# Whitening residual on one core: five engine programs with and without a loop over groups

## The chip, the cores and the metric

One Trainium2 chip, one of its cores. The time is the device time of one execution in microseconds (us). Each of the five engines of the core has its own program and its own queue: TensorE (PE in the profile, its weight loads PEld), VectorE (DVE), ScalarE (ACT), GpSimd (POOL) and SyncE (SP), which issues the data transfers. They meet at semaphores only.

## The reference

The input `x` is 32 x 128 x 56 x 56 in float32. It is group-normalised (32 groups of 4 channels, per sample), then whitened: the 128 channels form 16 groups of 8, and for each group the 8 x 8 covariance over all samples and pixels is taken, plus 0.0001 on the diagonal; its inverse square root multiplies the centred values. A weight and a bias per channel follow, and the input is added.

```
y   = (x - mean) / sqrt(var + 1e-5)          # per sample, 4 channels
cov = yc yc^T / M + 1e-4 I                   # 8 x 8, for each of 16 groups, M = 32*56*56
out = x + (cov^(-1/2) yc) * weight + bias
```

## The kernel before, in words

One group of 8 channels is 256 rows of 3136 pixels (32 samples by 8 channels), held as two tiles of 128 partitions (`TILES = 2`). There are 16 groups (`GROUPS`), and the kernel is a software pipeline over them: step i works on parts of the groups i + 1, i, i - 1 and i - 2 at once. Three slots (`RING = 3`) of `x_ring` and `hl_ring` hold groups in flight.

For one group, in order of time:

- SyncE loads the two tiles of x (`load`, L310), three groups ahead, and stores the two tiles of the result (L344).
- VectorE takes the statistics of the rows (`row_stats`, L422, 14 pieces). `stats_rows` to `stats_scale` (L425 to L467) turn them into the multiplier `y_mul` and the addend `y_add`, with two small products of TensorE and one root of ScalarE in between. L466 writes `y_add`, once per group, and releases GpSimd.
- GpSimd (`split`, L352 to L376) writes the normalised y in half precision to `hl_ring` (L363) and in float32 back to `x_ring` (L367), eight pieces of 784 pixels each. VectorE subtracts the one from the other to get the low part (`low_part`, L476, 14 pieces of 392 pixels), and GpSimd does the last piece itself (L371).
- TensorE turns 13 blocks (`turn`, L673), ScalarE copies each from PSUM to `hl_t` (`copy_turned`, L587), and TensorE adds its products up to the Gram matrix in `ps_gram` (`gram`, product at L653).
- A chain of 21 short steps ("hops") computes the inverse root of the covariance by eight polynomial iterations on 8 x 8 matrices: TensorE multiplies (`hop`), ScalarE or VectorE reads the result from PSUM (`read_hop` on both, L608 and L513), TensorE goes on. Its last hop makes the matrices `a_hi` and `a_lo`.
- TensorE applies them in 14 chunks of 448 pixels, three products each (`apply`), and ScalarE writes each chunk to `out_buf` (`finish`, L601).

The order within a step is written out by hand: a step has 28 half slots (`HALF_SLOTS`), and tables such as `APPLY_AT`, `QUAD_AT`, `HOP_AT`, `FINISH_AT` and `COPY_AT` say in which half slot of which step each piece of work of a group is issued. An entry of 28 or more falls into a later step. Each engine walks the same half slots and issues its own share; the semaphores carry the counts. With an integer group number a wait has a constant value; inside the loop the group number is a register expression, and the wait values are computed at run time.

Each engine's program calls `pipeline` (L288). It writes out the steps up to 3, then runs a loop (`eng.Fori`, L294) of three trips over a body of three steps, 4 to 12, so that the slot of the ring is a constant within the body, and then writes out the steps 13 to 18 (`FULL_LO = 4`, `FULL_HI = 13`, `LAST = 18`). Each engine has its own loop and its own branch; there is no barrier between engines in it.

Of the kernel before, what the change touches and what calls it, by code (L numbers as in the profile page):

```python
# [40 lines left out]
GROUPS = C // CG  # L41
# [3 lines left out]
RING = 3  # L45
# [98 lines left out]
def zca_residual(nc: bass.Bass, x: bass.AP, weight: bass.AP, bias: bass.AP, const: bass.AP, out: bass.AP):  # L144
    with ExitStack() as ctx:
# [94 lines left out]
        def k_(name, rows=P):  # L240
            lo, hi = COLS[name]
            return cst[0:rows, lo:hi]
# [19 lines left out]
        def wait_apart(eng, semaphore, value):  # L262


            eng.wait_ge(semaphore, value)
            eng.sem_inc(passed, 1)

        def out_tile(g, s):


            if isinstance(g, int) and g == GROUPS - 1:
                return x_ring[:, (g + 1) % RING, s, :]
            return out_buf[:, s, :]
# [6 lines left out]
        def in_step(lo, i, hi=GROUPS):  # L280

            return not isinstance(i, int) or lo <= i < hi
# [2 lines left out]

            return [(k, a // HALF_SLOTS) for k, a in enumerate(places) if a % HALF_SLOTS == j]

        def pipeline(eng, step, first, loop_lo, loop_hi, last):  # L288

            for i in range(first, loop_lo):
                step(i, i % RING, (i + 1) // RING)
            with eng.Fori(0, (loop_hi - loop_lo) // RING) as trip:  # L294
                for u in range(RING):
                    step(trip * RING + (loop_lo + u), (loop_lo + u) % RING, trip + (loop_lo + u + 1) // RING)
            for i in range(loop_hi, last + 1):
                step(i, i % RING, (i + 1) // RING)


        FULL_LO, FULL_HI = 4, 4 + RING * 3
        LAST = GROUPS + 2
        assert FULL_HI + 1 <= GROUPS

        block = ctx.enter_context(nc.Block())

        @block.sync
        def _(sp):
            def load(g, slot, s):
                sp.dma_start(x_ring[:, slot, s, :], x_dram[g, s]).then_inc(x_landed[slot][s], 16)  # L310

            def store_halves(g, s):

                n = APPLY_CHUNKS // TILES
                for lo, hi in ((0, n // 2 + 1), (n // 2 + 1, n)):
                    px = slice(lo * APPLY, hi * APPLY)
                    sp.wait_ge(out_ready, APPLY_CHUNKS * g + n * s + hi)
                    sp.dma_start(out_dram[g, s, :, :, px], out_tile(g, s)[:, px]).then_inc(out_stored[s], 16)

            for s in range(TILES):  # L320
                load(0, 0, s)
            sp.dma_start(cst[:], const).then_inc(const_landed, 16)
            with nc.allow_non_contiguous_dma(reason="256 channel scalars, once"):
                sp.dma_start(wb8[:, 0, :], weight.rearrange("(g j) o -> j (g o)", j=CG)).then_inc(const_landed, 16)
                sp.dma_start(wb8[:, 1, :], bias.rearrange("(g j) o -> j (g o)", j=CG)).then_inc(const_landed, 16)
            for g in range(1, RING):
                for s in range(TILES):
                    load(g, g, s)

            def step(i, slot, visit):  # L330
                for s in range(TILES):
                    if in_step(0, i, GROUPS - RING):

                        if s == TILES - 1:
                            wait_apart(sp, l_pool_ready, i + 1)
                        sp.wait_ge(l_ready, LOWS * i + min(LOW_TILE * (s + 1), LOWS))
                        load(i + RING, slot, s)
                    if in_step(2, i, GROUPS + 2):

                        if isinstance(i, int) and i - 2 == GROUPS - 1 and s == TILES - 1:  # L340
                            store_halves(i - 2, s)
                        else:
                            sp.wait_ge(out_ready, APPLY_CHUNKS * (i - 2) + APPLY_CHUNKS // TILES * (s + 1))
                            sp.dma_start(out_dram[i - 2, s], out_tile(i - 2, s)).then_inc(out_stored[s], 16)  # L344

            pipeline(sp, step, 0, FULL_LO, FULL_HI, LAST)
            for s in range(TILES):
                sp.wait_ge(out_stored[s], 16 * GROUPS + (16 if s == TILES - 1 else 0))

        @block.gpsimd  # L350
        def _(pool):
            def split(g, slot):  # L352

                wait_apart(pool, stat_step, STAT_OPS * (g + 1))
                for a in range(SPLITS + 1):

                    if a < SPLITS:
                        if a % (SPLITS // TILES) == 0 and (not isinstance(g, int) or g >= RING):

                            tiles = a // (SPLITS // TILES) + 1  # L360
                            wait_apart(pool, applied, APPLY_CHUNKS * (g - RING) + APPLY_CHUNKS // TILES * tiles)
                        y, h, by, plus = piece(slot, a)
                        nc.gpsimd.tensor_scalar(h, y, by, plus, ALU.mult, ALU.add).then_inc(h_ready, 1)  # L363
                    if a > 0:
                        y, h, by, plus = piece(slot, a - 1)
                        wait_apart(pool, h_ready, SPLITS * g + a)
                        nc.gpsimd.tensor_scalar(y, y, by, plus, ALU.mult, ALU.add).then_inc(y_ready, 1)  # L367
                    if a == SPLITS:

                        wait_apart(pool, y_ready, SPLITS * (g + 1))  # L370
                        nc.gpsimd.tensor_tensor(hl_ring[:, slot, TILES - 1, HW - POOL_LOW:, 0], y, h,  # L371
                                                ALU.subtract).then_inc(l_pool_ready, 1)
                    if a < MEAN_OPS:
                        mean_of_channels(g, slot, a)
                    if a == MEAN_OPS and in_step(0, g - 1):
                        tail_begin(g - 1, (slot - 1) % RING)  # L376

            def piece(slot, a):
                s, b = divmod(a, SPLITS // TILES)
                px = slice(b * SPLIT, (b + 1) * SPLIT)  # L380
                return (x_ring[:, slot, s, px], hl_ring[:, slot, s, px, 1],
                        y_mul[:, slot, s:s + 1], y_add[:, slot, s:s + 1])

            def mean_of_channels(g, slot, a):

                if a > 0:
                    wait_apart(pool, mean_step, MEAN_OPS * g + a)
                if a == 0:
                    ins = nc.gpsimd.tensor_tensor(dr[:], dev[:, slot], y_mul[:, slot], ALU.mult)
                if a == 1:  # L390
                    ins = nc.gpsimd.tensor_tensor(drs[:], dr[:, 0:1], dr[:, 1:2], ALU.add)
                if a == 2:
                    ins = nc.gpsimd.tensor_scalar(e_dr[:, slot], k_("e16"), drs[:, 0:1], None, ALU.mult)
                ins.then_inc(mean_step, 1)

            def tail_begin(g, slot):

                nc.gpsimd.tensor_copy(wb_g[:, slot],
                                      wb[:, bass.ds(g, 1), :].rearrange("p a b -> p (a b)")).then_inc(pool_tail, 1)
                wait_apart(pool, pool_tail, POOL_OPS * g + 1)  # L400
                nc.gpsimd.tensor_scalar(rw[:, slot], y_mul[:, slot], wb_g[:, slot, 1:2], None,
                                        ALU.mult).then_inc(pool_tail, 1)

            pool.wait_ge(wb_ready, 1)
            pool.wait_ge(const_landed, 48)

            def step(i, slot, visit):
                if in_step(0, i):
                    split(i, slot)
                elif in_step(0, i - 1):  # L410
                    tail_begin(i - 1, (slot - 1) % RING)

            pipeline(pool, step, -1, FULL_LO, FULL_HI, LAST)

        @block.vector
        def _(dve):
# [133 lines left out]
            def step(i, slot, visit):  # L550
                for j in range(HALF_SLOTS):
# [14 lines left out]
                    for k, back in due(STAT_DVE_AT, j):  # L566
                        if in_step(0, i + 1 - back):
                            (stats_rows, stats_mean, stats_var, stats_reciprocal, stats_heron,
                             stats_scale)[k](i + 1 - back, (slot + 1 - back) % RING)

            pipeline(dve, step, -1, FULL_LO, FULL_HI, LAST)

        @block.scalar
        def _(act):
# [70 lines left out]
                        if in_step(0, i - back):  # L645
                            copy_turned(i - back, (slot - back) % RING, q)

            pipeline(act, step, -1, FULL_LO, FULL_HI, LAST)

        @block.tensor  # L650
        def _(pe):
# [129 lines left out]
                        if in_step(0, i - back):  # L781
                            gram(i - back, QUADS - 1)

            pipeline(pe, step, -1, FULL_LO, FULL_HI, LAST)


_INS = ["x", "L0_conv_weight", "L0_conv_bias"]
# [24 lines left out]
```

## Time and profile before

| | us |
|---|---|
| three timed runs | 564.15, 544.78, 560.07 |
| their median | 560.07 |
| the profiled execution, own time | 543.21 |
| its span, first to last instruction | 541.4 |

The mean granted clock of TensorE in the profiled execution was 0.908 of full speed. The profile is of one execution. Times in its rows are microseconds from the start of the span. A row of the windows gives a stretch, its length, the busy time of each engine with the count of its instructions, TensorE's granted clock as a share of 2.4 GHz, the busy share of the DMA engines and GB/s. A row of the timeline gives start, busy time, engine, line, operation, output and inputs, count, and in brackets the idle time of the engine before it with what ended that. "issue" means that no semaphore event or other instruction accounts for the time.

### The profile page before, as it was taken

What the parts mean: (1) busy time and instruction counts of PE and PEld (TensorE: products, weight loads), DVE (VectorE), ACT (ScalarE), POOL (GpSimd) and SP (SyncE); (2) the same over time, 40 slices, a digit from 0 to 9 for tenths busy, and PEclk for the clock granted to TensorE, in tenths of its full rate; (3) what the DMA queues carried; (4) which work ended last, traced back from release to release, by engine and by line L of the source; (5) the groups of instructions that cost most, each with busy time, mean ns of one, the idle gap of its engine ahead of it and who ended that gap; (6) DMA issues with size and microseconds to landing.
All of it is one profiled execution on the core that took longest, in us unless ns stands there. A gap on an engine that the chain in (4) does not pass through costs nothing.

```text
span 541.4 us, 13595 instructions
## 1 busy us (share of the span) xinstructions
PE 432.5 (80%) x4578; PEld 288.3 (53%) x4578; DVE 376.7 (70%) x963; ACT 295.1 (54%) x689; POOL 379.1 (70%) x356
## 2 busy tenths in 40 slices
PE   0147589989989898849898975989898889899880
PEld 0136476655656565517565643656565657565330
DVE  1578867887798989727798854689899789563010
ACT  0013125664757575616767562666666576667471
POOL 0098958988497979791798979098989779792000
PEclk9999656996999999959999896999999999899577
DMA  8999555594969696944969593696969535264747
GB/s 192 224 220 221 129 120 120 125 313 107 283 177 282 195 285 200 279 152 105 294 177 293 170 289 109 159 314 153 312 168 317 131 84 135 55 150 119 178 110 249
DMA packets 9844, 104.12 MB, mean 192 GB/s; under 512 B 1328, under 2 KB 1328, under 8 KB 1712
## 3 DMA queue, kind: packets, MB, share of 16 engines
q1 hardware_dynamic: 9776, 103.22, 71.0%
q8 instruction: 42, 0.69, 0.6%
q14 instruction: 26, 0.21, 0.1%
HBM read 51.84 MB, written 51.38 MB: 191 GB/s over the span
## 4 chain that ended last, share of the span: by engine, by line
PE 53%; DVE 16%; issue 12%; DMA 8%; POOL 4%; ACT 4%; POOLq 0%; ACTq 0%; SPq 0%; DVEq 0%
PE ps_apply L653 18%; PE ps_turn L673 15%; PE ps_small L653 11%; DVE hl_ring L476 7%; PE ps_gram L653 7%; DMA out_dram<-out_buf 5%; DVE bn L422 5%; DMA x_ring<-in_x_dram 3%; POOL hl_ring L363 3%; PE ps_stat L653 2%; ACT x_ring L601 1%; POOL x_ring L367 1%; DVE pp L506 1%; ACT out_buf L601 1%; ACT a_hi L624 1%
## 5 line engine op out<-in xcount | busy, mean ns | idle before, releaser
L363 POOL TENSOR_SCALAR hl_ring<-x_ring,y_mul,y_add 128x784 f16<-128x784 f32 x128 | 175.3, 1369 | 105.3 <-DVE y_add L466 105.3
L476 DVE TENSOR_TENSOR hl_ring<-x_ring,hl_ring 128x392 f16<-128x392 f32 x224 | 175.4, 805 | 9.2 <-POOL x_ring L367 9.0
L601 ACT ACTIVATE out_buf<-ps_apply,fin_add,fin_mul 128x448 f32<-128x448 f32 x210 | 151.3, 720 | 17.5 <-PE ps_apply L653 16.3
L367 POOL TENSOR_SCALAR x_ring<-x_ring,y_mul,y_add 128x784 f32<-128x784 f32 x128 | 157.8, 1235 | 0.0
L673 PE MATMUL ps_turn<-cst,hl_ring 128*128 128x128 f32 (+1 forms) x800 | 142.3, 303 | 14.2 <-DVE hl_ring L476 14.2
L653 PE MATMUL ps_apply<-hl_ring,a_hi 128*128 128x448 f16 x448 | 134.5, 383 | 20.2 <-issue 15.1
L587 ACT COPY hl_t<-ps_turn 128x512 f32<-128x512 f32 (+1 forms) x208 | 116.2, 560 | 52.7 <-PE ps_turn L673 32.1
L422 DVE BATCH_NORM_STATS2 bn<-x_ring 128x6 f32<-128x448 f32 x224 | 130.2, 608 | 16.0 <-DMA x_ring<-in_x_dram 16.0
L673 PEld LDWEIGHTS ps_turn<-cst,hl_ring 128*128 128x128 f32 (+1 forms) x800 | 96.5, 151 | 31.2 <-DVE hl_ring L476 16.2
L653 PE MATMUL ps_gram<-hl_t 128*128 128x64 f16 (+1 forms) x1600 | 88.4, 199 | 7.3 <-ACT hl_t L587 6.7
L653 PEld LDWEIGHTS ps_gram<-hl_t 128*128 128x128 f16 (+1 forms) x1600 | 79.8, 102 | 22.0 <-ACT hl_t L587 17.9
L653 PE MATMUL ps_apply<-hl_ring,a_lo 128*128 128x448 f16 x224 | 84.9, 379 | 0.0
L608 ACT COPY yuz<-ps_small 8x24 f32<-8x24 f32 (+1 forms) x128 | 21.2, 166 | 104.9 <-PE ps_small L653 104.9
L653 PEld LDWEIGHTS ps_apply<-hl_ring,a_hi 128*128 128x128 f16 x448 | 29.8, 104 | 30.6 <-issue 19.7
L653 PEld LDWEIGHTS ps_small<-pp,yuz 8*8 8x8 f32 x224 | 11.0, 83 | 65.3 <-issue 65.3
L513 DVE SCALAR_TENSOR_TENSOR pp<-ps_small,cst 8x16 f32<-8x16 f32 x112 | 17.7, 158 | 33.6 <-PE ps_small L653 32.5
L653 PE MATMUL ps_small<-pp,yuz 8*8 8x8 f32 x224 | 22.0, 168 | 20.0 <-DVE pp L506 12.6
L653 PEld LDWEIGHTS ps_apply<-hl_ring,a_lo 128*128 128x128 f16 x224 | 22.6, 101 | 25.6 <-issue 5.0
L371 POOL TENSOR_TENSOR hl_ring<-x_ring,hl_ring 128x784 f16<-128x784 f32 x16 | 31.8, 1990 | 2.9 <-POOL x_ring L367 2.9
L653 PE MATMUL ps_small<-yuz,pp 8*8 8x8 f32 x480 | 30.0, 165 | 0.4 <-DVE pp L513 0.4
L653 PE MATMUL ps_small<-yuz 8*8 8x8 f32 x448 | 27.6, 166 | 2.9 <-ACT yuz L608 2.4
L577 ACT ACTIVATE root<-vareps 128x2 f32<-128x2 f32 x16 | 3.3, 204 | 35.7 <-DVE vareps L446 35.7
(68 smaller groups left out, 288.6 us busy)
## 6 DMA issues: line engine op xcount, KB each, us to landing
x_ring<-in_x_dram SPq DMA_DIRECT2D x32, 1568.0 KB, 11.7
out_dram<-out_buf SPq DMA_DIRECT2D x30, 1568.0 KB, 10.1
out_dram<-x_ring SPq DMA_DIRECT2D x1, 1568.0 KB, 11.2
out_dram<-x_ring SPq DMA_DIRECT2D x1, 896.0 KB, 10.2
out_dram<-x_ring SPq DMA_DIRECT2D x1, 672.0 KB, 11.0
cst<-const_dram SPq DMA_DIRECT2D x1, 444.0 KB
wb<-in_L_conv_weight_dram SPq DMA_DIRECT2D x1, 0.5 KB
wb<-in_L_conv_bias_dram SPq DMA_DIRECT2D x1, 0.5 KB
```

The lines of the kernel that those rows point to most:

```text
L363: nc.gpsimd.tensor_scalar(h, y, by, plus, ALU.mult, ALU.add).then_inc(h_ready, 1)
L367: nc.gpsimd.tensor_scalar(y, y, by, plus, ALU.mult, ALU.add).then_inc(y_ready, 1)
L371: nc.gpsimd.tensor_tensor(hl_ring[:, slot, TILES - 1, HW - POOL_LOW:, 0], y, h, ALU.subtract).then_inc(l_pool_ready, 1)
L422: nc.vector.bn_stats(bn[:, s, b, :], x_ring[:, slot, s, b * BN:(b + 1) * BN]).then_inc(bn_done, 1)
L476: nc.vector.tensor_tensor(hl[:, :, 0], x_ring[:, slot, s, px], hl[:, :, 1], ALU.subtract).then_inc(l_ready, 1)
L506: nc.vector.scalar_tensor_tensor(out=pp[:].rearrange("p (a b) -> p a b", a=2), in0=y2, scalar=POLY[0][1], in1=ai[:, 0:2 * CG].rearrange("p ...
L513: nc.vector.scalar_tensor_tensor(out=pp[:], in0=s_mm, scalar=POLY[it][1], in1=ai[:, 2 * CG * it:2 * CG * (it + 1)], op0=ALU.mult, op1=ALU. ...
L587: nc.scalar.copy(dst, ps_turn[0:rows, q % 2, 0:cols]).then_inc(turn_copied, 1)
L601: nc.scalar.activation(out_tile(g, s)[:, b * APPLY:(b + 1) * APPLY], ps_apply[:, bank, 0:APPLY], ACT.Identity, bias=fin_add[:, slot, s:s + 1],
L608: nc.scalar.copy(dst, src).then_inc(solve_read, 1)
L653: return nc.tensor.matmul(out_, lhsT, rhs, start=start, stop=stop, skip_group_check=True)
L673: ins = nc.tensor.transpose(ps_turn[0:n, q % 2, b * P:(b + 1) * P], words, k_("ident"))
```

## The change

`pipeline` loses the loop and the engine argument. It walks all steps from the first to the last with integer group numbers, so each of the five programs is one straight text in the same order, with the same buffers and the same waits, whose values are now all constants. The places where code asks `isinstance(g, int)` take the integer branch in every step.

```diff
-        def pipeline(eng, step, first, loop_lo, loop_hi, last):
-            for i in range(first, loop_lo):
+        def pipeline(step, first, last):
+            for i in range(first, last + 1):
                 step(i, i % RING, (i + 1) // RING)
-            with eng.Fori(0, (loop_hi - loop_lo) // RING) as trip:
-                for u in range(RING):
-                    step(trip * RING + (loop_lo + u), (loop_lo + u) % RING, trip + (loop_lo + u + 1) // RING)
-            for i in range(loop_hi, last + 1):
-                step(i, i % RING, (i + 1) // RING)
-        FULL_LO, FULL_HI = 4, 4 + RING * 3
         LAST = GROUPS + 2
-        assert FULL_HI + 1 <= GROUPS
...
-            pipeline(sp, step, 0, FULL_LO, FULL_HI, LAST)
+            pipeline(step, 0, LAST)
...
-            pipeline(pool, step, -1, FULL_LO, FULL_HI, LAST)
+            pipeline(step, -1, LAST)
```

The calls of the vector, scalar and tensor programs change like that of `pool`.

## Rows read from the trace of the kernel before

**Rows 1.** The page, part 1: engine, busy us, share of the span, instructions.

```profile
PE 432.5 (80%) x4578; PEld 288.3 (53%) x4578; DVE 376.7 (70%) x963; ACT 295.1 (54%) x689; POOL 379.1 (70%) x356
```

**Rows 2.** Windows, one per group: us, PE PEld DVE ACT POOL busy, PEclk, DMA, GB/s.

```profile
110.14:141.84 31.70, 28.75 (x288) 18.79 (x287) 23.75 (x60) 18.41 (x44) 23.00 (x22) 0.84 0.75 220
141.84:168.79 26.95, 24.83 (x289) 16.72 (x288) 23.92 (x61) 18.29 (x44) 23.74 (x22) 1.00 0.81 217
...
195.82:222.77 26.95, 24.78 (x289) 16.69 (x288) 24.03 (x61) 18.34 (x44) 23.76 (x22) 1.00 0.84 242
222.77:260.14 37.37, 27.15 (x289) 17.53 (x288) 21.37 (x60) 18.55 (x44) 22.03 (x22) 0.82 0.61 175
...
287.18:316.15 28.97, 26.49 (x289) 17.61 (x288) 22.77 (x60) 18.55 (x44) 24.62 (x22) 0.94 0.80 235
316.15:352.39 36.24, 27.08 (x289) 17.54 (x288) 21.89 (x60) 18.55 (x44) 22.52 (x22) 0.86 0.61 174
352.39:379.41 27.02, 24.86 (x289) 16.73 (x288) 23.86 (x60) 18.33 (x44) 23.99 (x22) 1.00 0.82 234
...
406.47:436.25 29.78, 26.21 (x288) 17.47 (x287) 23.54 (x61) 18.08 (x44) 23.11 (x22) 0.94 0.69 200
436.25:464.56 28.31, 24.99 (x288) 16.65 (x287) 23.97 (x60) 17.93 (x44) 23.98 (x22) 1.00 0.48 115
```

**Rows 3.** Timeline around 228 and 322 us, TensorE and ScalarE.

```profile
227.92 0.41 PE L653 MATMUL ps_gram<-hl_t 128*128 128x64 f16 x8 [0.18 <-ACT hl_t L587]
236.63 0.93 PE L653 MATMUL ps_apply<-hl_ring,a_hi 128*128 128x448 f16 x2 [8.29 <-issue]
238.92 0.37 ACT L587 COPY hl_t<-ps_turn 64x256 f32<-64x256 f32 x1 [10.43 <-issue]
...
328.50 0.92 PE L653 MATMUL ps_apply<-hl_ring,a_hi 128*128 128x448 f16 x2 [6.77 <-issue]
331.25 0.37 ACT L587 COPY hl_t<-ps_turn 64x256 f32<-64x256 f32 x1 [9.37 <-issue]
```

**Rows 4.** Timeline of TensorE at the same place of an ordinary group.

```profile
200.98 0.41 PE L653 MATMUL ps_gram<-hl_t 128*128 128x64 f16 x8 [0.18 <-ACT hl_t L587]
201.23 0.56 PE L653 MATMUL ps_apply<-hl_ring,a_hi 128*128 128x448 f16 x2
```

**Rows 5.** The chain that ended last, around 228 us: start, us, what.

```profile
228.49 6.14 issue
234.63 0.07 ACTq L294
...
234.77 4.15 issue
```

**Rows 6.** Windows during and after the two pauses, columns as in rows 2.

```profile
229.90:236.60 6.70, 0.00 (x0) 0.00 (x0) 0.00 (x0) 0.00 (x0) 6.49 (x10) 0.50 0.90 301
236.60:243.60 7.00, 5.56 (x25) 2.61 (x25) 3.01 (x10) 2.47 (x5) 6.92 (x6) 0.50 0.04 12
325.50:328.50 3.00, 0.00 (x1) 0.01 (x1) 0.00 (x0) 0.00 (x0) 2.79 (x5) 0.50 0.98 353
328.50:335.70 7.20, 5.32 (x25) 2.60 (x25) 3.60 (x10) 2.47 (x5) 7.20 (x8) 0.50 0.08 27
```

**Rows 7.** Timeline of TensorE in the step from 436.25 to 464.56.

```profile
463.87 0.16 PE L653 MATMUL ps_small<-tz,yuz 8*8 8x8 f32 x1 [1.13 <-issue]
```

**Rows 8.** Timeline of VectorE and GpSimd in the step from 406.47 to 436.25.

```profile
427.83 3.06 DVE L476 TENSOR_TENSOR hl_ring<-x_ring,hl_ring 128x392 f16<-128x392 f32 x2
...
428.50 1.95 POOL L371 TENSOR_TENSOR hl_ring<-x_ring,hl_ring 128x784 f16<-128x784 f32 x1 [0.18 <-POOL x_ring L367]
```

**Rows 9.** The page, part 5: VectorE's subtractions over the whole span.

```profile
L476 DVE TENSOR_TENSOR hl_ring<-x_ring,hl_ring 128x392 f16<-128x392 f32 x224 | 175.4, 805 | 9.2 <-POOL x_ring L367 9.0
```

**Rows 10.** DMA queues, from 141.84 to 406.47 and from 406.47 to the end.

```profile
q8 instruction: 25, 0.41, 0.7%
...
q8 instruction: 10, 0.16, 0.5%
```

More of the change, by code:

```diff
@@ L569, in step @@
                              stats_scale)[k](i + 1 - back, (slot + 1 - back) % RING)
-            pipeline(dve, step, -1, FULL_LO, FULL_HI, LAST)
+            pipeline(step, -1, LAST)
         @block.scalar
@@ L646, in step @@
                             copy_turned(i - back, (slot - back) % RING, q)
-            pipeline(act, step, -1, FULL_LO, FULL_HI, LAST)
+            pipeline(step, -1, LAST)
         @block.tensor
@@ L782, in step @@
                             gram(i - back, QUADS - 1)
-            pipeline(pe, step, -1, FULL_LO, FULL_HI, LAST)
+            pipeline(step, -1, LAST)
 _INS = ["x", "L0_conv_weight", "L0_conv_bias"]
```

## The prediction

> **What bounds the kernel now.** I read the page's busy shares first. No engine is full over the span: TensorE's matmuls are busy for 80% of it and GpSimd for 70% [rows 1]. An average says nothing about where the rest goes, so the second view cuts the span into one stretch per group, from one start of VectorE's last statistic (L466, once per group) to the next [rows 2]. The reader is to see two kinds of stretch. Ordinary ones at full TensorE clock (granted 1.00, the 2.4 GHz level) last 26.95, 26.95 and 27.02 us (three of five such rows), with TensorE busy 24.8, VectorE 23.9 and GpSimd 23.9 of them: the step is a ring of mutual waits with three engines nearly full, and TensorE is the tightest. Two stretches stand out at 37.37 us (222.77 to 260.14) and 36.24 us (316.15 to 352.39). They hold the same instructions (289 and 288 on TensorE, 44 on ScalarE) at a lower mean clock and a DMA share of 0.61 instead of 0.83. So something stops the core there, and these are the places where the loop of three groups turns back (three trips, thus two turns).
>
> The third view is the timeline at the two turns [rows 3]. After the Gram products at 227.92 TensorE does nothing until 236.63, an idle of 8.29 us put down to "issue", that is, to no semaphore; ScalarE stands for 10.43 us until 238.92 in the same way. At the second turn the figures are 6.77 us (TensorE, until 328.50) and 9.37 us (ScalarE, until 331.25). At the same place of an ordinary group TensorE goes from its Gram products at 200.98 to the next apply product at 201.23 [rows 4]. The chain of waits names the place: ScalarE's last activation ends at 228.49, then 6.14 us of issue, then its queue executes something of L294, which is the loop statement, then 4.15 us of issue again before the copy [rows 5]. Two pauses in a row on ScalarE, and one on TensorE, with the data ready: the engines wait for their program, not for each other.
>
> **What the change removes.** It removes the turn-backs: two per engine. VectorE, GpSimd and SyncE branch as well, but TensorE and ScalarE carry the long idle times, and everything else follows them within the step. The price is read best from the whole stretch, since a stall is partly absorbed by slack and partly paid again in clock. The first turn: 37.37 less an ordinary 27.0 is 10.4 us. The second: 36.24 less 27.0 is 9.2 us. Together 19.6 us [rows 2]. The pieces agree: TensorE idle 8.3 us at the first turn, and after it the granted clock stays at 0.50 (1.2 GHz) for 7.0 us from 236.60, while TensorE works [rows 3, 6]; seven microseconds at half rate cost at most 3.5, and 8.3 + 3.5 = 11.8 is above the 10.4 found, the rest having been slack. At the second turn 6.8 + half of 7.2 = 10.4 against 9.2 found. The fall of the clock begins during the idle time (0.50 already from 229.90 to 236.60, in which TensorE did nothing), so it goes with the stall and is not a second gain to be added.
>
> A price that only a page states speaks against the change: the Trainium skill, "Advanced Engine Details and Errata", Control Flow Timing, puts a compare-and-branch at about 108 ns. By that the two turns would be worth 0.2 us and the time would stay. The idle of 8.29 and 6.77 us in the timeline disagrees, so the sum doesn't go by it. The Trainium skill, "Runtime: NRT & Kernel Launch", Instruction fetch mechanics, says that prefetch is sequential and that a taken branch outside the held pages stalls until the page has come by DMA. The rows show a stall of that kind, and in both the DMA engines are over 0.90 busy with data while the engines stand [rows 6].
>
> **What is late next.** With the stalls gone a turn becomes an ordinary step of 27.0 us. The DMA engines then get no rest (after both turns their share is 0.04 to 0.08 for 7 us [rows 6]), but ordinary neighbours run back to back at a share of 0.81 to 0.84 without growing, so the transfers hold that rate. I expect TensorE's own sequence to set the step, as it does in the neighbours.
>
> **What the change adds.** Wait values that were computed in registers within the loop become constants, and instructions for this go from all five queues. That might gain. The flat steps that already exist tell the price from both sides. The one at full clock outside the loop (436.25 to 464.56) took 28.31 us against 27.0 in the loop, with 24.99 us TensorE busy against 24.8 to 24.9 [rows 2], so nothing was gained. It holds one pause of TensorE that has no semaphore either, 1.13 us before 463.87 [rows 7]; 28.31 - 1.13 = 27.2, an ordinary step. Bounds over the nine looped steps: a gain of at most TensorE's whole idle time, 27.0 - 24.85 = 2.15 us each, 19 us; a loss of at most what the two flat full steps at 406.47 and 436.25 had over 27.0, 2.8 and 1.3 us, mean 2.05, over nine steps 18 us. I take zero, the value of 27.2 against 27.0 with its pause taken out, the nearest row. The other flat step (29.78 us) ran at mean clock 0.94 and had two VectorE subtractions that took 3.06 us together while GpSimd ran its own 1.95 us subtraction [rows 8]. A subtraction takes VectorE 805 ns on the average [rows 9], so this cost some 1.5 us; it is a matter of phase, which can arise in either kernel.
>
> Program loading is the other thing that could be added. Instruction transfers of 16 KB (queue 8) number 25 in the 264.63 us of the nine looped steps, 0.41 MB, and 10 in the 134.9 us behind the loop [rows 10]. So the looped steps fetch their program anew each time, once per 10.6 us, and the flat text fetches no more. I cost this at zero; the cover is that each page comes during the work on the page before, and if that is gone a page costs what the step at 436.25 lost, 1.3 us.
>
> **Sum.** The profiled execution took 543.21 us (span 541.4 and 1.8 around it). Less 10.4 and 9.2 gives 523.6. The three timed runs were 544.78, 560.07 and 564.15; the profiled one is thus near the fastest, and the median of all four executions is (544.78 + 560.07)/2 = 552.4. The state of an execution (how much half clock it draws) will vary after the change as before, so the time that I name is the middle: 552.4 - 19.6 = 532.8 us. As a ratio, 523.6/543.2 = 0.964.
>
> **The rivals.**
> (a) The forecast: the turns go, the rest stays. 532.8 us; an execution like the profiled one 523.6, one like the slowest 564.15 - 19.6 = 544.6. Chance 0.73.
> (b) More than that: without stalls the clock also falls less elsewhere. The stretch 287.18 to 316.15 (28.97 us, mean clock 0.94) and the one before the loop (31.70 us, clock 0.84) hold 2.0 and 4.7 us over 27.0 [rows 2]. If these go too, another 6.7: 526.1 us, or 517 for one like the profiled one. For it: long busy stretches kept the full clock. Against it: these two dips came at no turn. Chance 0.12.
> (c) Flat steps run like the two flat ones of the trace, 2.05 us over 27.0 each. The nine steps now take 406.47 - 141.84 = 264.63 us; they would take 9 x 29.05 = 261.4. A gain of 3.2 only: 549.2 us, no change. For it: both flat full steps are longer than 27.0. Against it: each has its own cause, and one was a half clock. Chance 0.09.
> (d) The pauses belong to something else at that place and stay: 552.4 us, as the branch price of 108 ns of the page named above would have it. Against it stands the ordinary row of [rows 4]. Chance 0.02.
> (e) Slower: late program pages. TensorE pauses at every page boundary because the 16 KB transfer waits behind data traffic, as I take the pause before 463.87 to be. Price 1.3 us per page, 25 pages in nine steps: 32.5 us, less 19.6 that is gained, +12.9: 565.3 us. It turns the sign from 15 late pages on. Against it: about 10 pages came behind the loop with one such pause, and the four ordinary steps at 27.0 us, some ten pages, had none. Chance 0.04.
>
> A measurement of this kernel can tell about 2% from no change. Faster by over 2%: (a) and (b), 0.85. Within 2%: (c), (d) and a small part of (e), 0.12. Slower by over 2%: 0.03. The range runs from 517 (a fast execution with (b)) to 546 (a slow one of (a), with a pause or two of (e)). It leaves out most of (c), (d) and (e).
>
> **What would show it right or wrong.** In the profile after, cut in the same way, all nine steps that are now in the loop should take 27 us, or up to 29 where the mean clock is below 1.00; none should be over 31. No idle time of TensorE or ScalarE over 3 us put down to "issue" should stand behind the first load of constants, and L294 should be gone from the chain. TensorE's mean clock should rise from 0.908 to about 0.93, the instruction transfers stay near 42 of 16 KB, and the DMA share of every full step be above 0.75. It is wrong if steps of 36 us remain, (d); if every step is about 29 us at full clock, (c); or if pauses of 1 us without a semaphore come every 10 us, (e). If ordinary steps drop below 26.5 us, the register work was worth something and I costed it too low.

## The result and the profile after

The flat kernel took 563.17 us (median of 10 runs, 558.13 to 577.71) against 561.24 us for the kernel before in the same sessions (10 runs, 544.78 to 573.26). The forecast was 532.8 us, in a range of 517 to 546, so the flat kernel lies outside it. The ratio is 1.021 with a 95% interval of 1.012 to 1.030, where 0.964 was forecast; it is taken from the fast executions alone, as some of either kernel run a few per cent longer at a lower granted clock. The medians of all executions differ by 0.3%, and so did those of a later session (559.85 and 558.17 us). So nothing was gained, and whether the flat kernel is as much as 2% slower stays open.

The two profiles are not of like executions. The one before took 543.21 us, less than any of the ten timed ones; the one after took 567.7 us, more than its median. Differences between these two profiles are therefore larger than what the change did to the median.

The turns did go: L294 is nowhere in the chain, and no step holds a branch. But the nine steps that were the loop take 433.74 - 145.02 = 288.7 us in this profile, and took 264.6 in the one before. Windows of the profile after, one per group, cut and with columns as in [rows 2]:

```profile
117.14:145.02 27.88, 25.33 (x288) 16.82 (x287) 23.25 (x61) 17.93 (x44) 24.32 (x22) 1.00 0.79 194
145.02:175.35 30.33, 26.26 (x288) 17.33 (x287) 22.28 (x60) 18.05 (x44) 24.63 (x22) 0.94 0.79 231
175.35:210.57 35.22, 27.70 (x287) 18.09 (x286) 23.40 (x61) 18.04 (x44) 23.94 (x22) 0.87 0.75 201
210.57:240.44 29.87, 27.27 (x289) 18.25 (x288) 24.00 (x60) 18.14 (x44) 23.93 (x22) 0.93 0.73 180
240.44:269.89 29.45, 25.02 (x287) 16.67 (x286) 23.94 (x61) 17.93 (x44) 23.97 (x22) 0.99 0.82 239
269.89:308.28 38.39, 30.01 (x289) 19.91 (x288) 24.02 (x60) 18.24 (x44) 22.84 (x22) 0.78 0.70 181
308.28:336.18 27.90, 25.14 (x288) 16.71 (x287) 23.30 (x61) 17.93 (x44) 24.34 (x22) 1.00 0.79 194
336.18:366.77 30.59, 26.32 (x288) 17.31 (x287) 22.27 (x61) 18.05 (x44) 24.63 (x22) 0.94 0.79 230
366.77:402.49 35.72, 27.74 (x287) 18.00 (x286) 23.36 (x60) 18.04 (x44) 23.93 (x22) 0.86 0.75 198
402.49:433.74 31.25, 28.16 (x288) 18.75 (x287) 24.93 (x61) 18.07 (x43) 23.18 (x22) 0.88 0.73 189
...
461.57:488.63 27.06, 24.87 (x288) 16.61 (x287) 23.95 (x61) 17.93 (x44) 23.98 (x22) 1.00 0.50 120
```

Of the nine steps (the second to tenth row) every third is long: 35.22, 38.39, 35.72. Of the nine, one alone (27.90 us) is within two microseconds of the ordinary 27.0, and the first true one comes when the loads are over (461.57, DMA share 0.50). The timeline of TensorE shows what stands in the long steps, and in the step ahead of the second of them:

```profile
197.79 0.24 PE L646 MATMUL ps_small<-yuz,pp 8*8 8x8 f32 x4
203.35 0.90 PE L666 MATMUL ps_turn<-cst,hl_ring 128*128 128x128 f32 x3 [5.32 <-issue]
...
266.77 0.17 PE L646 MATMUL ps_small<-tz,yuz 8*8 8x8 f32 x1
269.18 0.17 PE L646 MATMUL ps_small<-tz,yuz 8*8 8x8 f32 x1 [2.24 <-issue]
...
301.72 0.58 PE L666 MATMUL ps_turn<-cst,hl_ring 128*128 128x128 f32 x2 [5.63 <-issue]
...
395.49 0.90 PE L666 MATMUL ps_turn<-cst,hl_ring 128*128 128x128 f32 x3 [5.78 <-issue]
```

These are pauses of the kind of [rows 3] and [rows 7], idle with no semaphore, without any branch near. At 269.18 one even falls between the two matmuls of one product. The DMA queues between one long pause and the next, and inside two of the pauses (198.49 to 203.35 and 296.08 to 301.72), of the profile after:

```profile
q8 instruction: 7, 0.11, 0.5%
...
q8 instruction: 7, 0.11, 0.6%
...
q8 instruction: 1, 0.02, 1.6%
...
q8 instruction: 1, 0.02, 1.2%
```

Seven pages of 16 KB of program from pause to pause (203.35 to 301.72, and 301.72 to 395.49), which are three steps each, and exactly one page starts within each of the long pauses. So the period of three steps is that of the program's pages: three steps are seven pages, and the same place of a step meets a page boundary again after three.

Counting TensorE's instructions in the profile shows it exactly. With matmuls, weight loads and semaphore instructions all counted, the seven pauses of over 1 us put down to issue have 1217, 2497, 3009, 4289, 4801, 6081 and 6593 instructions ahead of them. Any two of these numbers differ by a multiple of 256, and 1217, 3009, 4801 and 6593 by 1792 = 7 x 256, which is three steps. The trace's records of the DMA packets show, at each of the seven, a page that landed 1.3 to 1.6 us before TensorE went on; at 203.35 its transfer ran from 200.67 to 201.94.

What the data transfers do meanwhile, windows ahead of, in and behind the first pause, columns as above:

```profile
188.50:192.20 3.70, 3.70 (x51) 2.46 (x50) 3.65 (x8) 2.36 (x7) 3.70 (x4) 1.00 0.00 0
192.50:200.60 8.10, 5.53 (x75) 3.61 (x72) 5.61 (x15) 4.25 (x10) 7.46 (x6) 1.00 0.93 208
198.49:203.35 4.86, 0.00 (x1) 0.00 (x1) 0.00 (x0) 0.36 (x1) 1.66 (x1) 0.79 0.96 316
203.40:208.00 4.60, 4.60 (x33) 3.36 (x34) 1.61 (x7) 1.46 (x4) 0.00 (x0) 0.50 0.23 98
```

TensorE stands while a load and a store fill the DMA engines (share 0.96), and goes on after them at half clock (0.50), as it did after the turns in [rows 6]. The page seems to wait in the same DMA engines behind the data. That is theory A. TensorE's idle time put down to issue (total, times, longest) adds up to 28.8 us in this profile, against 17.2 us before, of which 15.1 at the two turns. The first row is of the profile before:

```profile
PE ps_apply L653 <- issue: 15.1, 2, 8.3
...
PE ps_turn L666 <- issue: 16.7, 3, 5.8
PE ps_small L646 <- issue: 11.2, 5, 4.5
PE ps_gram L646 <- issue: 0.9, 2, 0.5
```

### The profile page after: what moved, and what is told of

It is laid out like the page before. It is cut to its first block, busy times and chain, and to the rows that moved or that the text cites. A ratio compares the mean times of both kernels' runs of the same rounds, so it can differ in the third digit from the quotient of the medians.

```text
span 565.9 us, 12188 instructions
## 1 busy us (share of the span) xinstructions
PE 447.1 (79%) x4578; PEld 297.0 (52%) x4578; DVE 377.8 (67%) x963; ACT 292.2 (52%) x689; POOL 384.1 (68%) x356
## 4 chain that ended last, share of the span: by engine, by line
PE 55%; DVE 28%; issue 8%; DMA 3%; ACT 3%; POOL 1%; SPq 0%; ACTq 0%; POOLq 0%; DVEq 0%
PE ps_apply L646 19%; PE ps_turn L666 16%; DVE hl_ring L469 13%; PE ps_small L646 10%; DVE bn L415 8%; PE ps_gram L646 7%; DMA x_ring<-in_x_dram 3%; DVE pp L499 2%; PE ps_stat L646 2%; ACT a_hi L617 1%; DVE a_lo L531 1%; ACT x_ring L594 1%; POOL hl_ring L356 1%; PE ps_small L750 1%; DVE var L431 1%
## 5 line engine op out<-in xcount | busy, mean ns | idle before, releaser
L356 POOL TENSOR_SCALAR hl_ring<-x_ring,y_mul,y_add 128x784 f16<-128x784 f32 x128 | 172.3, 1346 | 124.3 <-DVE y_add L459 124.3
L666 PE MATMUL ps_turn<-cst,hl_ring 128*128 128x128 f32 (+1 forms) x800 | 148.2, 312 | 31.9 <-issue 16.7
L360 POOL TENSOR_SCALAR x_ring<-x_ring,y_mul,y_add 128x784 f32<-128x784 f32 x128 | 162.4, 1271 | 0.0
L646 PE MATMUL ps_apply<-hl_ring,a_hi 128*128 128x448 f16 x448 | 137.7, 391 | 4.4 <-DVE a_lo L531 4.4
L666 PEld LDWEIGHTS ps_turn<-cst,hl_ring 128*128 128x128 f32 (+1 forms) x800 | 99.3, 156 | 55.7 <-issue 26.4
L646 PE MATMUL ps_gram<-hl_t 128*128 128x64 f16 (+1 forms) x1600 | 91.1, 202 | 4.6 <-ACT hl_t L580 3.6
L646 PEld LDWEIGHTS ps_gram<-hl_t 128*128 128x128 f16 (+1 forms) x1600 | 82.7, 104 | 18.4 <-ACT hl_t L580 14.0
L646 PEld LDWEIGHTS ps_apply<-hl_ring,a_hi 128*128 128x128 f16 x448 | 31.0, 106 | 15.2 <-DVE a_lo L531 6.5
L364 POOL TENSOR_TENSOR hl_ring<-x_ring,hl_ring 128x784 f16<-128x784 f32 x16 | 33.3, 2080 | 2.9 <-POOL x_ring L360 2.9
L646 PE MATMUL ps_small<-pp,yuz 8*8 8x8 f32 x224 | 21.9, 168 | 16.6 <-DVE pp L499 12.2
L439 DVE TENSOR_SCALAR vareps<-ps_stat 128x2 f32<-128x2 f32 x16 | 2.5, 158 | 43.2 <-PE ps_stat L646 43.2
```

The costliest lines, as they stand in the source:

```text
L646: return nc.tensor.matmul(out_, lhsT, rhs, start=start, stop=stop, skip_group_check=True)
L666: ins = nc.tensor.transpose(ps_turn[0:n, q % 2, b * P:(b + 1) * P], words, k_("ident"))
```

## The experiments

Against A stand rival B (the clock falls by itself in long work, the pages are incidental), C (data traffic contends with the engines' own work), and D (waits with constants are slower than those with registers).

**Transfers cut by columns.** Each load and store of 1568 KB is issued as CUT transfers; semaphore counts are multiplied to match, order and bytes are the same. The same edit was made to both kernels:

```diff
-                sp.dma_start(x_ring[:, slot, s, :], x_dram[g, s]).then_inc(x_landed[slot][s], 16)
+                for q in range(CUT):
+                    px = slice(q * (HW // CUT), (q + 1) * (HW // CUT))
+                    sp.dma_start(x_ring[:, slot, s, px], x_dram[g, s, :, :, px]).then_inc(x_landed[slot][s], 16)
...
-                    dve.wait_ge(x_landed[slot][s], 16 * (visit + 1))
+                    dve.wait_ge(x_landed[slot][s], 16 * CUT * (visit + 1))
```

The flat kernel, CUT = 4:

> The flat kernel with each 1568 KB load and store issued as four column quarters (784 pixels, 3136-byte pieces) instead of one; order, waits and bytes are the same. Theory A: TensorE's 16 KB program pages arrive late because each waits in the DMA engines behind a whole data transfer (8 pieces of 12.5 KB per engine); with small pieces the page starts within about 3 us, the pauses of 4 to 6 us go, and the nine middle steps return to 27 us: 525 to 540 us. Rival B: the flat kernel is slow because TensorE's clock falls by itself under long work, and pages have nothing to do with it: 555 to 570 us as before. Rival C: DMA volume contends with the engines; smaller pieces make it worse: 570 us or more.

Measured 528.8 us (523.1 to 532.83, 4 runs), the kernel before 552.18 in the same session. TensorE's issue pauses fell to 3.0 us:

```profile
PE ps_small L652 <- issue: 3.0, 3, 1.4
```

The total is as theory A forecast, but the steps are not all back at 27 us. The nine take 393.81 - 135.11 = 258.7 us; two of them are at 27.0, and three are at 30 with the clock at 0.89, for instance

```profile
135.11:165.74 30.63, 27.50 (x288) 18.09 (x287) 23.10 (x60) 18.22 (x44) 24.16 (x22) 0.89 0.73 226
```

TensorE has no pause of over 0.5 us put down to issue in this step. So a part of the lost time is falls of the clock without a long pause.

The loop kernel, CUT = 4:

> The kernel before (with its loop) with the same cut of loads and stores. Theory A: the two turns wait for pages too, so they shrink from 8.3 and 6.8 us to some 3 to 4 us each (two pages in a row at some 1.5 us), and the small late pages go: 535 to 550 us, that is 5 to 12 us above the flat kernel with cut transfers. Rival B: 545 to 565 us, unchanged. Rival C: slower than before.

Measured 534.1 us, ratio to before 0.973 (0.963 to 0.982). That is just below A's 535 to 550, and 5.3 us above the flat kernel with the same cut, as expected. Its figure for the turns did not hold: 3 to 4 us each were expected, and the two hold 10.7 us together, from 15.1.

```profile
PE ps_apply L659 <- issue: 10.7, 2, 5.6
...
216.20:251.99 35.79, 28.23 (x289) 18.17 (x288) 22.04 (x60) 18.67 (x44) 22.82 (x22) 0.81 0.58 181
...
309.10:345.13 36.03, 27.62 (x289) 17.91 (x288) 22.16 (x61) 18.67 (x44) 22.44 (x22) 0.86 0.59 183
```

The two turn steps are still long, and the nine looped steps take 399.17 - 135.20 = 264.0 us against 264.6 uncut. In these profiles the loop kernel gained 0.7 of its 12.2 us inside the loop; the rest came in the written-out steps ahead of it and behind it.

B forecast no change in either kernel, C a loss in both, and neither came. B falls as the cause of the long steps. Falls of the clock without a pause remain, as the 30.63 us above shows.

CUT = 8, the flat kernel first, then both kernels in one session:

> The flat kernel with each load and store cut into eight by columns (392 pixels, 1568-byte pieces). Theory A: pages start earlier still, the last pauses go, 520 to 530 us, unless the small pieces cost the transfers more than 10 percent, which the slack of the transfers hides. If pieces of 1.5 KB are too dear: 535 us or more, with loads landing late.

> The flat kernel with transfers cut in eight by columns, timed again beside the loop kernel with the same cut. Theory A: 517 to 525 us.

> The kernel with the loop and transfers cut in eight by columns. Theory A: with pages prompt, what is left between loop and flat is the two turn-backs alone, each still a pause of one or two page fetches of 1 to 2 us and its wake: 4 to 12 us above the flat kernel with the same cut, 525 to 533 us. If the turn-backs cost 19.6 us by themselves, as the prediction had it, 537 to 545 us.

Measured for the flat one 520.88 us (ratio 0.945, 0.933 to 0.957) and then 517.13 us (0.941, 0.934 to 0.948); for the loop 530.93 us (0.963, 0.950 to 0.977). In the flat kernel's profile the waits of TensorE hold no row of issue at all, and its steps are what was forecast for the change (eleven of its twelve rows are within 0.01 us of the first one shown, the twelfth has a fall of the clock):

```profile
107.13:134.18 27.05, 24.86 (x288) 16.61 (x287) 23.98 (x61) 17.92 (x44) 23.99 (x22) 1.00 0.78 237
...
296.50:328.19 31.69, 28.73 (x288) 18.76 (x287) 23.75 (x60) 18.41 (x44) 22.99 (x22) 0.84 0.70 212
```

The loop kernel with the same cut still has its two turns; windows and the two pauses of its timeline:

```profile
134.48:161.42 26.94, 24.82 (x289) 16.71 (x288) 23.95 (x60) 18.28 (x44) 23.76 (x22) 1.00 0.78 231
...
215.65:247.68 32.03, 26.74 (x289) 17.50 (x288) 22.59 (x60) 18.66 (x44) 23.20 (x22) 0.89 0.67 198
...
303.12:338.48 35.36, 29.39 (x289) 18.82 (x288) 22.54 (x60) 18.86 (x44) 22.49 (x22) 0.81 0.64 189
```

```profile
225.71 0.93 PE L659 MATMUL ps_apply<-hl_ring,a_hi 128*128 128x448 f16 x2 [4.49 <-issue]
...
312.74 0.92 PE L659 MATMUL ps_apply<-hl_ring,a_hi 128*128 128x448 f16 x2 [4.05 <-issue]
```

The pauses at the turns fell from 8.3 and 6.8 us to 4.5 and 4.1 us. The times of the page transfers say where: uncut, the page that TensorE lacks starts 5.7 and 4.0 us into the pause (at 233.99 and 325.76), with transfers in eight 1.7 and 1.5 us into it (at 222.88 and 310.17). What follows takes 2.6 to 2.8 us each time, a transfer of 1.1 to 1.2 us and some 1.5 us until TensorE goes on.

The loop kernel's total is as theory A had it (525 to 533), but flat and loop now differ by 13.8 us, where 4 to 12 were expected. The two turn steps hold (32.03 - 27.05) + (35.36 - 27.05) = 13.3 us. Over all nine steps the two profiles differ by 259.3 - 248.1 = 11.2 us, as two other looped steps took 28.3 us and the flat kernel had its one fall of the clock. With prompt pages the change thus does gain, by 13.8 us instead of 19.6.

Not all of what the cut gave the flat kernel is this. Between its profiles uncut and in eight (spans 565.9 and 511.1 us) 40.6 us lie in the nine steps, 10.8 ahead of them and 3.4 behind; of the 10.8, 2.8 us are that the constants landed earlier (TensorE's first wait fell from 20.8 to 18.0 us).

**Only the loads, or only the stores, cut in four.**

> The flat kernel with the loads alone cut in four by columns; stores stay whole. Theory A: a page still waits behind a store, some 7 to 9 us, which is just within a page's 10 to 12 us; about half of the gain: 535 to 550 us.

> The flat kernel with the stores alone cut in four by columns; loads stay whole. Theory A: the same from the other side, 535 to 550 us; both together account for the gain of the full cut.

Loads cut: 530.38 us (525.35 and 535.42, two runs), issue pauses 6.2 us. Stores cut: 559.57 us (542.28 to 566.11, 8 runs), pauses 9.2 + 5.8 = 15.0 us. Neither is in the range of 535 to 550 that was expected. Cutting the loads gives nearly all of the gain. Cutting the stores gives none that a spread of 24 us between executions could show, though the pauses of its profile are fewer than the 28.8 us uncut. So it is chiefly the loads that a late page waits behind. Why loads more than stores was not found.

**When each page's transfer starts.** The flat kernel has the same 36 page boundaries behind its first in each version, and TensorE's instruction count says when it crosses each. From a crossing to the start of the next page's transfer, in us:

| loads and stores | mean | longest | pauses in all |
|---|---|---|---|
| whole | 7.1 | 13.8 | 28.8 |
| stores in four | 6.6 | 13.1 | 15.0 |
| loads in four | 5.7 | 10.2 | 6.2 |
| both in four | 5.3 | 9.0 | 3.0 |
| both in eight | 3.0 | 6.4 | 0 |

In each of these profiles a page starts only after TensorE has crossed the boundary ahead, so it is fetched one page ahead. Program and boundaries are the same in all five, and the start moves with the size of the pieces: the page is held up behind the data. An ordinary page lasts 3 x 27.0 / 7 = 11.6 us, and a transfer with what follows takes 2.5; by estimate a page that starts about 9 us late or later makes TensorE stand. The pauses of over 1 us in the uncut profile had starts 9.5 to 13.8 us late.

**Stores of an eighth.** The store of every tile but the last is cut down to 392 of 3136 pixels, and the rest of the output is left out:

```diff
-   sp.dma_start(out_dram[i - 2, s], out_tile(i - 2, s)).then_inc(out_stored[s], 16)
+   sp.dma_start(out_dram[i - 2, s, :, :, 0:392], out_tile(i - 2, s)[:, 0:392]).then_inc(out_stored[s], 16)
```

> The flat kernel storing only the first 392 of 3136 pixels of each result tile (all but the last tile), so that an eighth of the store bytes is left; loads are unchanged. Theory A: the page waits behind a load at most, some 7 us instead of up to 14, which is less than the 10 to 12 us that a page lasts, so no pause of TensorE over 1.5 us without a semaphore: 525 to 540 us. Rival B: 555 to 570 us. Rival C: faster as well, but then pauses at page boundaries should still be there.

Measured 533.69 and 556.36 us. The profile is of the latter, and its pauses were still 18.8 us. The expectation that pauses over 1.5 us would go was a miss: the longest is 4.5 us, and a page started as late as 13.1 us after its crossing, behind the whole loads, where 7 us at most were expected. It agrees with the run above that the loads matter. The total, from two executions 23 us apart, is inconclusive.

**Page boundaries moved.** 128 instructions without work stand ahead of TensorE's program, while it waits for the constants:

```diff
+            for _ in range(128):
+                pe.sem_inc(passed, 1)
             pe.wait_ge(const_landed, 48)
```

> The flat kernel with 128 semaphore increments ahead of TensorE's program, in the time in which it waits for the constants, so that every page boundary moves by half a page and no work changes. Theory A: the pauses move by 128 instructions to other operations, and their sizes change since they meet the transfers in another phase; the total may be anything from 535 to 575 us, but the pauses stand at the new boundaries. Rivals B and C: same time as flat, within 1.5%, and long steps at the same operations.

Measured 557.87 us (557.42, 558.32), ratio 1.016 (1.009 to 1.024), so about the same total. The pauses moved away from the turned blocks (L666) and stand ahead of other products:

```profile
321.29 0.18 PE L646 MATMUL ps_small<-yuz,pp 8*8 8x8 f32 x1 [3.85 <-issue]
...
416.59 0.17 PE L646 MATMUL ps_small<-yuz,pp 8*8 8x8 f32 x1 [3.41 <-issue]
```

A small one of 2.4 us still stands at L666. In the count of TensorE's instructions the five pauses come after 1985, 3777, 5569, 7361 and 9153: the same places modulo 256 as in the flat kernel (1217 + 3 x 256 = 1985), though each operation now stands 128 instructions later. No data, wait or operation of the pipeline changed, only where the pages begin. So the pauses follow the boundaries of the program's text, which none of B, C and D explains. That the total hardly moved fits seven boundaries spread over three steps, some of which meet a load at any offset; this last was not tested.

**One trip of the loop.** `FULL_HI = 4 + RING * 1`: the loop has one trip over steps 4 to 6, and no branch is taken. It was meant to keep the register waits in these steps. The trace shows that it did not: TensorE executed 1 register operation (ALU_OP) where the kernel before has 474, and 400 semaphore instructions as the flat kernel. This is in effect the flat kernel once more.

> The kernel before with one trip of the loop (steps 4 to 6) instead of three; steps 7 to 12 are written out. No branch is taken, so there is no turn-back, but steps 4 to 6 keep their register instructions and with them shorter pages in steps. Theory A: no pause of 6 to 8 us at a turn, but late pages as in the flat kernel in the steps 7 to 12: 545 to 565 us. Rival D (flat steps are slow because waits with constants are slower than with registers): steps 4 to 6 at 27 us and steps 7 to 12 slower at full clock without any pause at a page boundary.

Measured 566.39 us (546.11 to 573.63, 3 runs) against 559.36 for before, with 545 to 565 expected. No turn, and pauses all the same, again at 1217, 2497, 3009, 4289, 4801, 6081 and 6593 instructions, and at 7873:

```profile
PE ps_small L653 <- issue: 20.6, 8, 4.2
```

It cannot tell about rival D, as no wait with a register is left in it. D falls by the kernels cut in eight: 27.05 us with constants and 26.94 to 26.95 with registers.

**The flat kernel again.**

> The flat kernel itself, unchanged, in the same session as the two cut ones, for a second profile and the ratio to the kernel before. Theory A: 555 to 570 us, pauses of 4 to 6 us where the first profile has them, in the third, sixth and ninth step of the stretch that was the loop. Rival B: long steps in other places than in the first profile.

Measured 559.85 us (543.7 to 573.79, 5 runs) beside 558.17 for before. The first profile has its long steps as the second, fifth and eighth of the nine (the expectation counted from the row before). In this one the fifth and eighth were long, 37.51 and 37.45 us, and the second was 29.79, so two of three places came again. At the other, with 3009 instructions ahead, the page came in time. The pauses of over 1 us stand at 1217, 2497, 4289, 4801, 6081, 6593 and 7873 instructions: which boundaries cost something varies from one execution to the next, and all of them are page boundaries.

**Transfers cut by partitions**, four transfers of 32 partitions each, to tell the size of the pieces from that of the transfer:

> The flat kernel with each load and store issued as four transfers of 32 partitions each, so that the pieces stay at 12.5 KB and only the number of transfers and the bytes per transfer change. Theory A1 (a page waits behind whole transfers, so bytes per transfer count): as good as the cut by columns, 522 to 535 us. Theory A2 (a page waits behind a number of pieces, whose size counts, however they are grouped into transfers): no better than flat, 555 to 570 us.

Measured 968.05 us. The test failed for a reason of its own: the window of this kernel from 200 to 700 us reads

```profile
200.00:700.00 500.00, 252.96 (x2341) 162.19 (x2340) 170.21 (x493) 148.56 (x351) 165.76 (x176) 0.68 0.25 108
```

The DMA share is 0.25 while the kernel waits for transfers (half of its chain is DMA): a quarter of the engines does the work. The Trainium skill, "DMA: Bandwidth & Descriptors", Why a DMA increments its semaphore by 16 and not by 1, says that a transfer runs on the largest number of engines, up to 16, that divides the slowest dimension on both of its sides. That of the output and the input in memory is 4 samples here, so it would be 4 of 16; the share of 0.25 agrees. Piece size and transfer size are thus not told apart.

## Why the prediction was wrong

Six of the nine looped steps of the kernel before were ordinary, the three in [rows 2] and these, in the same columns:

```profile
168.79:195.82 27.03, 24.85 (x289) 16.72 (x288) 23.85 (x60) 18.32 (x44) 24.00 (x22) 1.00 0.83 237
...
260.14:287.18 27.04, 24.87 (x289) 16.73 (x288) 23.86 (x60) 18.34 (x44) 24.00 (x22) 1.00 0.82 236
...
379.41:406.47 27.06, 24.98 (x289) 16.80 (x288) 23.76 (x61) 18.34 (x44) 24.02 (x22) 1.00 0.83 238
```

- **What bounds the kernel, and the ring at 27.0 us.** Right. With prompt pages the flat kernel's steps are 27.05 us.
- **The turn-backs cost 19.6 us and would go.** Right in kind, too large in size: with transfers in eight, 13.8 us. Uncut, 5.7 and 4.0 us of the two pauses are the missing page waiting for its transfer to start. The flat kernel doesn't get rid of such waits, but meets them elsewhere.
- **Constant waits worth zero.** Right: 27.05 us flat and 26.94 in the loop, in the kernels cut in eight.
- **The base.** 552.4 us was the middle of four executions; ten gave 561.24, so 9 us of the miss in the time itself, though not in the ratio, lie there.
- **Program loading at zero.** This is the step that failed. It was reasoned from the number of pages (25 in nine steps [rows 10], fewer after: 37 against 42 in all), and that part was right. What counted was when each page's transfer got its turn. The prediction had one instance before it, the pause of 1.13 us at 463.87 [rows 7], and took it for nearly harmless. That page's transfer started at 461.46, just as a store ended: it was late in the same way. The prediction also took the undisturbed looped steps as a sample of pages at any phase. It counted four; there were six. They were a sample of one layout: the loop's body starts at the same place of a page on each trip, and its boundaries, it seems, mostly had their page in time. Flat, the seven boundaries of three steps stand elsewhere, and some have it late. Why the loop's layout fared better was not tested.
- **Rival (e), late pages, chance 0.04.** The right mechanism with the wrong weight and price. It assumed 1.3 us at every page; in fact a part of the pages paid, up to 5.8 us each, with the clock at half after the long ones. In the profile after the nine steps hold 288.7 - 9 x 27.05 = 45 us over ordinary ones, pauses and time at the lower clock together, where (e) had 32.5. A part of that is falls of the clock of their own, as in the kernel cut in four. That the time of (e), 565.3 us, is near the measured 563.17 is luck: it stands on a base 9 us too low, and charges 1.3 us to every page where few paid and those mostly more.
- **Range and own time.** 523.6 us was named for an execution like the profiled one, with nine steps of 264.6 - 19.6 = 245.0 us. The flat kernel with transfers in eight has 248.1 us for them, 4.6 of it one fall of the clock: the number belonged to a kernel whose pages arrive in time. Its total of 512.87 us is lower for what the cut gains outside these steps.

The Trainium skill, "Runtime: NRT & Kernel Launch", Instruction fetch mechanics, calls the cost of a page crossing mostly hidden. The runs disagree for this kernel (28.8 us of issue pauses). The Trainium skill, "DMA: Bandwidth & Descriptors", Queues, rings and completion order, says that a DMA engine takes a whole packet from one queue before it turns to the next. That would make a page wait behind a large load and less behind a small one; the order 28.8, 3.0, 0 us of pauses for transfers uncut, in four and in eight agrees, but no run here shows the turn-taking itself, and the small effect of the stores is not explained by it.

What is shown: the pauses of the flat kernel stand at page boundaries (the count of instructions in four profiles, the padded kernel among them), they end when a page has landed, the start of that page's transfer moves with the size of the data's pieces, and cutting the loads removes the pauses with most of the time. Left open: why stores weigh less than loads, and what the falls of the clock without a pause come from.

## What to carry to other kernels

A straight program is fetched while it runs, a page ahead, and here it waited behind the data. Where an engine issues many instructions (TensorE here, a page each 12 us) and the data come in transfers of over a megabyte, look for idle time put down to issue without a semaphore and count the instruction pages between two such pauses. Cut the loads first, then unroll: unrolling alone gave 1.021 of the time before, cutting in eight alone 0.963, both together 0.941 (517.13 us), the best version found. Cut along the free dimension; a cut along the partitions that leaves 4 as the slowest dimension in memory, as here, ran at a quarter of the DMA share.

## What the hardware showed that was not expected

- Page lateness follows the layout of the text: 128 idle instructions ahead of everything moved pauses of 4 us to other operations.
- A single 16 KB page started up to 13.8 us after TensorE had crossed into the page before it, while transfers of 1568 KB were under way, and TensorE went on 1.3 to 1.6 us after it had landed.
- The same number of bytes in transfers of 32 partitions ran at a DMA share of 0.25 and took 968 us.
- The flat kernel cut in eight ran between 512.87 and 519.16 us in its second session, the kernel before between 548.38 and 567.22. Much of that spread may be of the same origin; no run shows it.
